# Sparse attention with gathered far keys: the gathered latents of a tile restacked by one DMA and transposed as one block

## The chip, the core and the metric

One core of one Trainium2 chip runs the kernel. The metric is device microseconds of one execution; the number for the kernel before is the median of three runs. TensorE is called PE, VectorE DVE, ScalarE ACT, GpSimd POOL and SyncE SP. SP computes nothing here: it waits on semaphores and issues DMAs, in the order of its program.

## The reference

Eight sequences of 256 tokens of width 128 go through three blocks, each followed by a layernorm of the sum with its input. The first is sparse attention, the second a retention over `ctx`, the third a mixture of 8 experts of which each token takes 2.

```python
# sparse attention; KV latent of 32, 8 heads of 64, rope part of 32
c_kv = x @ W_dkv                                   # [8, 256, 32]
I = einsum('bths,h->bts', relu(indexer scores), idx_w)
I = where(last 64 positions, +inf, I); I = where(causal, -inf, I)
_, idx = top_k(I, 96)                              # 64 near keys, 32 far keys a query
key_c, value = (c_kv @ W_uk)[idx], (c_kv @ W_uv)[idx]
key_r = pope((x @ W_kr)[idx], angles of the rank 0..95)
attn = softmax((query_c . key_c + query_r . key_r) * scale)
x = layernorm(x + (attn @ value) @ W_out)
x = layernorm(x + retention(x, ctx, ctx))          # 16 heads of 8, decay masks
# experts
p, e = top_k(softmax(x @ gate.T), 2)
x = layernorm(x + sum over the 2 of p * (relu(x @ w1[e] + b1[e]) @ w2[e] + b2[e]))
```

## The kernel before

**Steps and slots.** The work is a software pipeline. `program` walks steps -2 to 8, and in each step 20 slots; each engine runs the same walk with its own functions, so the order on every engine is the order of slots, written out by hand. In step n a slot holds a piece of stage A (indexer, keys and queries of batch n+1), of stage B (attention of batch n), of stage C (retention of batch n-1, and of batch n in the last slots) and of stage D (router of batch n-2). Stage A runs two slots ahead, so that `stage_a(13)` is in slot 11 and `stage_a(17)` in slot 15. From step 2 on, tiles of 128 sorted tokens go through their experts in the slots of `TILE_SLOTS` (`tile`). Groups of batches (0; 1, 2; 3, 4; 5, 6) share a sorted list; a group's list is made in slot 2 of the step two after its last batch (`tile_list`), and its first tile comes in slot 8 (slot 7 in step 8). After step 8 the last batch goes through all experts densely.

**Stage B, tile by tile.** A tile is 16 queries with 8 heads, 128 rows. Tiles 0 to 3 see near keys only; tiles 4 to 15, the far tiles, see 96 near and 32 gathered far keys a query. For a far tile T: in slot T-1 PE gathers the far keys' 96 components by a product with one-hot columns `oh` into bank `bG` (`gather`), and DVE scales them into `gs[:, g % 2, :]` (96 partitions, 512 columns: 16 queries by 32 far keys; g = T-4). In slot T PE makes the scores in bank `bS` (`scores`, which reads `gs`), DVE adds the mask and takes the maximum (`nmx`), ACT takes the exponential (`pp`), DVE normalises (`ppn`). The first 32 partitions of `gs` are the far keys' latents, which the weighted sum needs with the keys on partitions.

**A pass.** In the second part of each slot s PE makes a pass on bank `bM`: it waits for `m_out` of the pass before, weighs tile s-2 (`weigh`, lines 1049 and 1054, with `pts`, `ckw` and `vgs`), transposes the latents of tile s (`far_latents`: four products of a 32 by 128 block of `gs` with a 32 by 32 identity, line 847 by way of `flip`), and transposes the weights `ppn` of tile s-1 (`turn`, again line 847). The last product counts `m_full`. ACT then copies `pts`, `vgs` (line 1438) and the output `ots` out of `bM` and counts `m_out`. DVE does not overwrite `gs[:, g % 2, :]` before the pass that read it (`m_full`).

**SP's queue.** SP carries the expert weights (`wt`, 578 KB a tile, four buffers), the sorted rows (`xs`), the stored results (`expert_rows`), the inputs (`xn`, `xr`, `cn`), the outputs, and for stage A the far slots: in slot 11 it waits for DVE's `a_slot`, stores `ja` and `jb` to `far_slots`, waits for both to land (`d_put`), waits until DVE has read the old `sidx` (`o_ready`, line 550), and broadcasts 1536 KB back into `sidx`. In slot 2 of a listing step it waits for the list (`l_row`), loads three tiles' weights, waits until POOL's scatters landed (`d_sent`) and loads four tiles' rows.

Of the kernel before, what the change touches and what calls it, by code (L numbers as in the profile page):

```python
# [35 lines left out]
NT = L // TQ  # L36
T0 = WIN // TQ
# [27 lines left out]
LIST_SLOT, FIRST_SLOT = 2, 6  # L65
MEAN_LATE = 8
# [147 lines left out]
def build(nc, io, out):  # L214
    ctx = ExitStack()
    with ctx:
# [80 lines left out]
        vgs = sb("vgs", [128, 2, 128])  # L297
# [45 lines left out]
        bM = pb("bM")  # L343
# [11 lines left out]
        d_put = [sig(f"d_put{i}", 32, 1) for i in range(2)]  # L355
        d_idx = [sig(f"d_idx{i}", 16) for i in range(2)]
# [71 lines left out]
        def program(stage_a, stage_b, stage_c, stage_d, tile_list, tile, collect, summed, means, normed, dense, dense_end):  # L428

            listed = {GROUPS[g][0][-1] + 2: g for g in range(len(GROUPS))}  # L430
            for step in range(-2, NB + 1):
# [4 lines left out]
                for s in range(NS):  # L436
# [66 lines left out]
        def _(sp):  # L503
# [30 lines left out]
            def stage_a(s, i):  # L534
# [5 lines left out]
                if s == 13:  # L540
# [6 lines left out]
                    sp.dma_start(put, jb[:, :]).then_inc(d_put[i.par].sem, 16)  # L547
                    sp.wait_ge(d_put[i.par].sem, d_put[i.par].at(i.half, 32))
# [98 lines left out]
            program(stage_a, stage_b, stage_c, stage_d, tile_list, tile, collect, summed, means, normed, dense, dense_end)  # L647
# [5 lines left out]
        def _(pool):  # L653
# [146 lines left out]

            def tile(g, k, q):
                pass
# [31 lines left out]
            program(stage_a, stage_b, stage_c, stage_d, tile_list, tile, collect, summed, means, normed, dense, dense_end)  # L834
# [4 lines left out]
        def _(pe):  # L839
# [204 lines left out]
            def weigh(i, tile):  # L1044
# [7 lines left out]
                for c in range(4) if g >= 0 else ():  # L1052
                    for j in range(4):
                        last = MM(bM[32 * j:32 * j + 32, WEIGHED:WEIGHED + 32].rearrange("p (a q) -> p a q", a=2)[:, :, 4 * c:4 * c + 4],  # L1054
                                  vgs[:, g % 2, 32 * c:32 * c + 32],
# [4 lines left out]
            def stage_b(s, i):  # L1060
# [13 lines left out]
                if 1 <= s <= NT + 1:  # L1074
# [4 lines left out]
                    if T0 <= s < NT:  # L1079
                        far_latents(i, s)  # L1080
# [157 lines left out]

            def tile(g, k, q):
# [59 lines left out]
            program(stage_a, stage_b, stage_c, stage_d, tile_list, tile, collect, summed, means, normed, dense, dense_end)  # L1299
# [3 lines left out]
        def _(act):  # L1303
# [110 lines left out]
            def stage_b(s, i):  # L1414
# [15 lines left out]
                if 1 <= s <= NT + 1:  # L1430
# [6 lines left out]
                    if T0 <= s < NT:  # L1437
                        last = copy(vgs[:, s % 2, :], bM[:, LATENT:LATENT + 128])
# [58 lines left out]

            def tile(g, k, q):
# [42 lines left out]
            program(stage_a, stage_b, stage_c, stage_d, tile_list, tile, collect, summed, means, normed, dense, dense_end)  # L1541
# [4 lines left out]
        def _(dve):  # L1546
# [151 lines left out]
            def stage_b(s, i):  # L1698
# [221 lines left out]

            def tile(g, k, q):
# [64 lines left out]
            program(stage_a, stage_b, stage_c, stage_d, tile_list, tile, collect, summed, means, normed, dense, dense_end)  # L1986
# [34 lines left out]
```

## Time and profile before

| | us |
|---|---|
| three runs, median (lowest to highest) | 737.36 (731.06 to 742.05) |
| the profiled execution | 729.12 |
| its span, first to last instruction | 727.3 |
| mean granted PE clock of it | 0.884 of full |

All durations in this document come from the one profiled execution unless said otherwise. Its span lacks 1.8 us of its own time; it is 8.2 us below the median of the three runs.

### The profile page before, as it was taken

The page shows a single profiled execution, that of the slowest core. Times are in us where ns is not written, and L with a number is a line of the kernel's source. Part 1 is how long each engine was busy: PE and PEld are TensorE (multiplying, and loading weights), DVE is VectorE, ACT ScalarE, POOL GpSimd, SP SyncE. Part 2 cuts the span into 40 slices and gives each one's busy share as a digit, 9 for nine tenths or more (in the row PEclk, how much of TensorE's full clock was granted, in tenths as well). Part 3 has the DMA queues.
Part 4 walks back from the last instruction along what each step waited for, and adds up shares of the span by engine and source line. Part 5 has one row for each costly group of instructions (what it writes and reads, how often), then busy time and mean ns, then how long its engine had stood idle before and what let it go on. Part 6 is the DMA issues. An engine that isn't in the chain of part 4 may idle for free.

```text
span 727.3 us, 22796 instructions
## 1 busy us (share of the span) xinstructions
PE 614.1 (84%) x8533; PEld 473.0 (65%) x8533; DVE 479.7 (66%) x1743; ACT 368.6 (51%) x1273; POOL 273.8 (38%) x441
## 2 busy tenths in 40 slices
PE   5479969997999799969998999789967996578794
PEld 4246746674678677746677778657765776367694
DVE  1948658867885787677856986688755675323434
ACT  4444546554465575555454766454634644234442
POOL 0406513802830174149701560188723001452153
PEclk9757797898699999986899999968987999769998
DMA  5110260030315421313063415140533222348770
GB/s 156 50 60 3 71 244 2 3 112 4 127 29 186 134 79 34 103 25 126 11 202 107 122 44 175 52 150 17 181 90 111 82 82 76 131 133 267 230 211 22
DMA packets 43428, 73.47 MB, mean 101 GB/s; under 512 B 7664, under 2 KB 31544, under 8 KB 42168
## 3 DMA queue, kind: packets, MB, share of 16 engines
q1 hardware_dynamic: 41528, 68.36, 29.9%
q0 software_dynamic: 1792, 3.67, 1.7%
q8 instruction: 68, 1.11, 0.7%
q14 instruction: 40, 0.33, 0.1%
HBM read 61.69 MB, written 10.32 MB: 99 GB/s over the span
## 4 chain that ended last, share of the span: by engine, by line
PE 43%; POOL 9%; issue 9%; DVE 7%; ACT 5%; DMA 2%; POOLq 0%; DVEq 0%
PE bM L847 6%; PE bG L1006 5%; PE bH L1218 5%; PE bR L1235 4%; PE bS L1025 3%; POOL sorted_tokens L797 2%; PE bM L1049 2%; PE bM L1054 2%; PE bR L1140 2%; PE bW L1280 2%; PE bS L1022 2%; PE bC L1157 2%; ACT ht L1506 2%; PE bW L1235 1%; PE bC L847 1%
## 5 line engine op out<-in xcount | busy, mean ns | idle before, releaser
L1424 ACT ACTIVATE pp<-pp,nmx 128x224 f32<-128x224 f32 x96 | 46.5, 485 | 80.7 <-DVE nmx L1736 80.6
L1742 DVE TENSOR_TENSOR gs<-bG,rank_t 96x512 f32<-96x512 f32 x96 | 65.5, 682 | 16.6 <-PE bG L1006 16.5
L1506 ACT ACTIVATE ht<-bH,wt 128x128 f32<-128x128 f32 x192 | 54.9, 371 | 34.2 <-PE bH L1218 34.2
L1805 DVE TENSOR_TENSOR sm<-bC,cst 128x512 f32<-128x512 f32 x64 | 43.6, 681 | 30.1 <-PE bC L1157 29.5
L1436 ACT COPY pts<-bM 128x256 f32<-128x256 f32 x96 | 35.4, 369 | 54.9 <-PE bM L847 54.5
L1006 PE MATMUL bG<-oh,kspl 128*96 128x512 f32 x160 | 60.6, 462 | 0.0
L1235 PE MATMUL bR<-wt,ht 128*128 128x128 f32 x328 | 46.6, 287 | 15.4 <-DVE taken L1882 12.9
L743 POOL TENSOR_TENSOR r<-x,cst 128x256 f32<-128x256 f32 x8 | 5.8, 724 | 142.2 <-DVE x L1769 142.2
L1218 PE MATMUL bH<-xt,wt 128*128 128x128 f32 x384 | 54.7, 288 | 4.6 <-issue 2.6
L1724 DVE TENSOR_SCALAR ppn<-pp,rls 128x224 f32<-128x224 f32 (+1 forms) x128 | 49.0, 383 | 14.1 <-DVE rls L1721 0.5
L847 PE MATMUL bM<-cst,ppn 128*128 128x128 f32 (+1 forms) x224 | 56.2, 323 | 1.7 <-DVE ppn L1724 1.7
L1235 PEld LDWEIGHTS bR<-wt,ht 128*128 128x128 f32 x328 | 42.8, 198 | 20.4 <-issue 14.7
L1736 DVE CUSTOM_DVE_ANT_0 pp<-bS,cst 128x224 f32<-128x224 f32 x96 | 36.5, 381 | 28.0 <-PE bS L1025 27.9
L1218 PEld LDWEIGHTS bH<-xt,wt 128*128 128x128 f32 x384 | 50.3, 202 | 6.5 <-issue 3.3
L1157 PE MATMUL bC<-qV,kS 128*128 128x512 f32 x64 | 36.9, 577 | 12.3 <-DVE sm L1805 9.4
L1049 PEld LDWEIGHTS bM<-pts,ckw 96*32 96x32 f32 x1024 | 21.1, 113 | 39.2 <-issue 38.4
L1054 PE MATMUL bM<-pts,vgs 128*32 128x8 f32 x3072 | 46.6, 182 | 0.0
L1025 PE MATMUL bS<-gs,qall 96*32 96x128 f32 x768 | 44.2, 305 | 1.2 <-DVE gs L1742 0.2
L847 PE MATMUL bM<-cst,gs 32*128 32x32 f32 x384 | 44.2, 237 | 0.0
L797 POOL DMA_INDIRECT sorted_tokens<-x,slot x28 | 29.9, 1068 | 37.8 <-DVE slot L1911 22.6
L785 POOL DMA_INDIRECT gb<-expert_rows,slot x28 | 29.8, 1064 | 34.6 <-DMA expert_rows<-ot 27.4
L1054 PEld LDWEIGHTS bM<-pts,vgs 128*32 128x32 f32 x3072 | 42.6, 119 | 0.0
(297 smaller groups left out, 1594.7 us busy)
## 6 DMA issues: line engine op xcount, KB each, us to landing
wt<-in_experts SPq DMA_DIRECT2D x64, 578.0 KB, 4.3
sidx<-far_slots SPq DMA_DIRECT2D x8, 1536.0 KB, 6.7
xs<-sorted_tokens SPq DMA_DIRECT2D x56, 64.0 KB, 3.8
expert_rows<-ot SPq DMA_DIRECT2D x56, 64.0 KB, 3.6
sorted_tokens<-acc SPq DMA_DIRECT2D x11, 256.0 KB, 7.7
cst<-shape_constants SPq DMA_DIRECT2D x1, 1603.5 KB, 6.3
xn<-in_x SPq DMA_DIRECT2D x8, 128.0 KB, 5.5
xr<-in_x SPq DMA_DIRECT2D x8, 128.0 KB, 3.0
```

The lines of the kernel that those rows point to most:

```text
L797: nc.gpsimd.indirect_dma_start(xs_dram[g][:, :], bass.IndirectOffsetOnAxis(ap=slot[:, n, 2 * k + t:2 * k + t + 1], axis=0), x2[:, n, t, :] ...
L847: return MM(dst, src, ident[lo:lo + n, lo:lo + n], is_transpose=True, start=True, stop=True)
L1006: last = MM(w[0:96, :], table, oh[:, pair % 2, kt, SLOTS * (tile % 2):SLOTS * (tile % 2) + SLOTS], start=(n == 0), stop=(n == len(products ...
L1025: last = MM(bS[32 * c:32 * c + 32, o + 96:o + SW], qall[0:96, p, 128 * tile + 32 * c:128 * tile + 32 * c + 32], gs[:, g % 2, 128 * c:128 * ...
L1054: last = MM(bM[32 * j:32 * j + 32, WEIGHED:WEIGHED + 32].rearrange("p (a q) -> p a q", a=2)[:, :, 4 * c:4 * c + 4], vgs[:, g % 2, 32 * c:3 ...
L1157: full(MM(w[:, :], kS[:, t, g, :], qV[:, g, :, :], start=True, stop=True))
L1218: last = MM(w[:, 128 * f:128 * f + 128], wt[:, t % NW, 128 * f:128 * f + 128], xt[:, t % 2, :], start=True, stop=True)
L1235: last = MM(w[:, 0:128], ht[:, t % 2, f, :], wt[:, t % NW, W2_AT + 128 * f:W2_AT + 128 * f + 128], start=(f == 0), stop=(f == 3))
L1424: AC(pp[:, s % 2, 0:w], bS[:, 0:w] if s < T0 else pp[:, s % 2, :], ACT.Exp, scale=1.0 if s < T0 else -1.0, bias=nmx[:, s % 2:s % 2 + 1], a ...
L1506: last = AC(ht[:, t % 2, f, :], w[:, 128 * f:128 * f + 128], ACT.Relu, bias=wt[:, t % NW, FF + f:FF + f + 1])
L1724: TS(ppn[:, t % 2, 0:w], pp[:, t % 2, 0:w], rls[:, t % 2:t % 2 + 1], None, ALU.mult).then_inc(s_nrm.sem, 1)
L1742: TT(gs[:, g % 2, :].rearrange("p (t j) -> p t j", j=FAR), bG[0:96, :].rearrange("p (t j) -> p t j", j=FAR), rank_t[:, :].rearrange("p (o ...
```

## The change

The four transposes a far tile become one. A DMA by SP restacks the 32 by 512 latents of `gs` into `vstk`, 128 partitions by 128 (partition 4l + c holds latent l of column block c); PE transposes this block at once, one pass later than before (in the pass of slot T+1, ahead of the transposes of `ppn` of the same tile), and waits for the DMA (`d_lat`). ACT's copy into `vgs` moves with it and reads its source with a stride of 4, to undo the interleaving; `vgs` has one buffer in place of two. DVE waits for the DMA of tile T-2 before it overwrites `gs`, in place of the pass. SP waits for `gs` (`g_out`) and for the pass that last read `vstk` (`m_full`).

Around it SP's order changes: the wait for `d_put`, the wait for `o_ready` and the broadcast into `sidx` move from slot 11 to slot 15; the wait for the list and the three weight loads move from slot 2 to slots 4, 5 and 6, with the wait for the scatters and the four row loads in slot 5 (`fetch`). POOL's instructions and their order stay as they are.

```diff
+FETCH_SLOTS = (4, 5, 6)
-        vgs = sb("vgs", [128, 2, 128])
+        vstk, vgs = sb("vstk", [128, 2, 128]), sb("vgs", [128, 128])
+        d_lat = [sig(f"d_lat{i}", 96) for i in range(2)]
...
 # program
+                    if step in listed and s in FETCH_SLOTS:
+                        fetch(listed[step], FETCH_SLOTS.index(s))
...
 # SP, stage_a
                     sp.dma_start(put, jb[:, :]).then_inc(d_put[i.par].sem, 16)
+                if s == 17:
+                    row = slots_dram[i.par]
                     sp.wait_ge(d_put[i.par].sem, d_put[i.par].at(i.half, 32))
                     sp.wait_ge(o_ready.sem, o_ready.at(i.n - 1, 6))
...
 # SP, stage_b
+                if s == int(s) + 0.25 and T0 <= int(s) + 1 < NT:
+                    g = int(s) + 1 - T0
+                    sp.wait_ge(g_out.sem, g_out.at(i.n, g + 1))
+                    if g >= 2:
+                        sp.wait_ge(m_full.sem, m_full.at(i.n, int(s)))
+                    sp.dma_start(vstk[:, g % 2, :], gs[0:32, g % 2, :].rearrange("l (c j) -> l c j", c=4)).then_inc(d_lat[g % 2].sem, 16)
...
 # SP
             def tile_list(g):
-                sp.wait_ge(l_row.sem, l_row.at(g, 1))
-                for k in range(NW - 1):
+                pass
+            def fetch(g, k):
+                if k == 0:
+                    sp.wait_ge(l_row.sem, l_row.at(g, 1))
+                if k < NW - 1:
                     load_weights(g, k)
-                sp.wait_ge(d_sent.sem, d_sent.at(GROUPS[g][0][-1], 64))
-                for k in range(NX):
-                    load_rows(g, k)
+                if k == 1:
+                    sp.wait_ge(d_sent.sem, d_sent.at(GROUPS[g][0][-1], 64))
+                    for m in range(NX):
+                        load_rows(g, m)
...
 # PE
             def far_latents(i, tile):
                 g = tile - T0
-                for c in range(4):
-                    o = LATENT + 32 * c
-                    flip(bM[:, o:o + 32], gs[0:32, g % 2, 128 * c:128 * c + 128], 32)
+                pe.wait_ge(d_lat[g % 2].sem, d_lat[g % 2].at(i.n, 16 * (g // 2 + 1)))
+                flip(bM[:, LATENT:LATENT + 128], vstk[:, g % 2, :], 128)
...
-                    if T0 <= s < NT:
-                        far_latents(i, s)
+                    if T0 < s <= NT:
+                        far_latents(i, s - 1)
...
 # ACT, stage_b
-                    if T0 <= s < NT:
-                        last = copy(vgs[:, s % 2, :], bM[:, LATENT:LATENT + 128])
+                    if T0 < s <= NT:
+                        last = copy(vgs[:, :].rearrange("p (c l) -> p c l", c=4),
+                                    bM[:, LATENT:LATENT + 128].rearrange("p (l c) -> p c l", c=4))
...
 # DVE, stage_b, ahead of the write of gs
-                    dve.wait_ge(m_full.sem, m_full.at(i.n, s - 1))
+                    if g >= 2:
+                        dve.wait_ge(d_lat[g % 2].sem, d_lat[g % 2].at(i.n, 16 * (g // 2)))
```

PE in slot 6 of step 0, from the scores of tile 6 to the end of the pass (`oh` and `kstk` are the gather, `pts` with `ckw` and `vgs` the weighing). Before:

```order
L1022 MATMUL bS<-kd,qall 128x96 [waits s_max]
L1025 MATMUL bS<-gs,qall 32x128 [waits g_out]
L1025 MATMUL bS<-gs,qall 32x128 x3
L1006 MATMUL bG<-oh,kstk 96x512 [waits g_out]
L1049 MATMUL bM<-pts,ckw 32x32 [waits m_out]
L1049 MATMUL bM<-pts,ckw 32x32 x3
L1054 MATMUL bM<-pts,vgs 32x2x4 x16
L847 MATMUL bM<-cst,gs 128x32 x4
L847 MATMUL bM<-cst,ppn 128x128 [waits s_nrm]
L847 MATMUL bM<-cst,ppn 128x128
```

And now:

```order
L1045 MATMUL bS<-kd,qall 128x96 [waits s_max]
L1048 MATMUL bS<-gs,qall 32x128 [waits g_out]
L1048 MATMUL bS<-gs,qall 32x128 x3
L1029 MATMUL bG<-oh,kstk 96x512 [waits g_out]
L1071 MATMUL bM<-pts,ckw 32x32 [waits m_out]
L1071 MATMUL bM<-pts,ckw 32x32 x3
L1076 MATMUL bM<-pts,vgs 32x2x4 x16
L870 MATMUL bM<-cst,vstk 128x128 [waits d_lat1]
L870 MATMUL bM<-cst,ppn 128x128 [waits s_nrm]
L870 MATMUL bM<-cst,ppn 128x128
```

Nothing else moves on PE: four products of the pass become one, with a wait on a DMA.

SP in step 2, where the first group's list is made (`lrow` is the read of the list, `ISA` an address). Before:

```order
L194 TENSOR_LOAD lrow [waits l_row]
L194 ISA x8
L590 ISA
L590 DMA wt<-in_experts 128x1156
L590 ISA
L590 DMA wt<-in_experts 128x1156
L590 ISA
L590 DMA wt<-in_experts 128x1156
L581 DMA xs<-sorted_tokens 128x128 [waits d_sent]
L581 DMA xs<-sorted_tokens 128x128 x3
L545 DMA far_slots<-ja 128x32 [waits a_slot]
L547 DMA far_slots<-jb 64x32
L551 DMA sidx<-far_slots 128x6144 [waits o_ready,d_put1]
```

And the same place now, as far as the store of `jb`:

```order
L573 DMA vstk<-gs 128x1x128 [waits g_out] x2
L195 TENSOR_LOAD lrow [waits l_row]
L195 ISA x8
L605 ISA
L605 DMA wt<-in_experts 128x1156
L573 DMA vstk<-gs 128x1x128 [waits m_full,g_out]
L605 ISA
L605 DMA wt<-in_experts 128x1156
L596 DMA xs<-sorted_tokens 128x128 [waits d_sent]
L596 DMA xs<-sorted_tokens 128x128 x3
L573 DMA vstk<-gs 128x1x128 [waits m_full,g_out]
L605 ISA
...
L573 DMA vstk<-gs 128x1x128 [waits m_full,g_out] x4
L549 DMA far_slots<-ja 128x32 [waits a_slot]
L551 DMA far_slots<-jb 64x32
```

Twelve DMAs a batch stand in SP's row now, each behind a wait on DVE and, from the third, on PE, and the loads stand between them; the broadcast stands behind the twelfth.

## Rows read from the trace of the kernel before

**Rows 1.** The page, chain that ended last: shares of the span by engine, by line

```profile
PE 43%; POOL 9%; issue 9%; DVE 7%; ACT 5%; DMA 2%; POOLq 0%; DVEq 0%
PE bM L847 6%; PE bG L1006 5%; PE bH L1218 5%; PE bR L1235 4%; PE bS L1025 3%; POOL sorted_tokens L797 2%; PE bM L1049 2%; PE bM L1054 2%; PE bR L1140 2%; PE bW L1280 2%; PE bS L1022 2%; PE bC L1157 2%; ACT ht L1506 2%; PE bW L1235 1%; PE bC L847 1%
```

**Rows 2.** Pieces of that chain: start us, us, what

```profile
189.80 1.18 PE bM L847 x6
602.54 0.73 PE bM L847 x6
```

**Rows 3.** Stretches, us: PE, PEld, DVE, ACT, POOL busy (instructions), PEclk, DMA share, GB/s

```profile
251.00:269.00 18.00, 17.23 (x216) 12.84 (x215) 16.80 (x61) 13.67 (x53) 9.91 (x19) 1.00 0.41 120
269.00:300.00 31.00, 30.91 (x580) 24.32 (x578) 23.67 (x78) 19.32 (x61) 10.89 (x22) 1.00 0.19 60
473.00:496.00 23.00, 20.17 (x188) 14.16 (x187) 19.52 (x70) 11.23 (x44) 19.71 (x29) 0.65 0.36 119
331.00:343.00 12.00, 12.00 (x134) 7.93 (x133) 9.12 (x37) 4.62 (x19) 11.20 (x19) 0.50 0.24 82
366.00:378.00 12.00, 12.00 (x236) 9.89 (x225) 8.62 (x34) 6.35 (x23) 0.00 (x0) 1.00 0.59 208
```

**Rows 4.** PE in order of time, step 4, full clock: start us, us, line, out<-in

```profile
366.76 0.60 PE L847 MATMUL bW<-cst,qn 128*128 128x128 f32 x4
367.20 0.38 PE L847 MATMUL bC<-cst,rT 128*128 128x128 f32 x2
...
374.00 0.43 PE L847 MATMUL bM<-cst,gs 32*128 32x32 f32 x4
374.36 0.44 PE L847 MATMUL bM<-cst,ppn 128*128 128x128 f32 x2
```

**Rows 5.** PE in order of time, step 4, half clock

```profile
333.43 0.63 PE L847 MATMUL bM<-cst,gs 32*128 32x32 f32 x4
333.99 0.69 PE L847 MATMUL bM<-cst,ppn 128*128 128x128 f32 x2
...
340.94 1.11 PE L847 MATMUL bC<-cst,rqs 128*128 128x128 f32 x4
341.85 0.58 PE L1022 MATMUL bS<-kd,qall 128*128 128x96 f32 x2
```

**Rows 6.** Line 847 in PE's weight load: min/median/max ns, first and last start, forms

```profile
L847 PEld LDWEIGHTS bM<-cst,gs x384: 132/138/219, 59.5 to 602.6; 32*128 32x128 f32 x192
L847 PEld LDWEIGHTS bM<-cst,ppn x224: 123/142/257, 46.2 to 605.4; 128*128 128x128 f32 x96, 128*96 128x96 f32 x16
```

**Rows 7.** DMA issues: count, KB each, median us from issue to landing; last, min/median/max

```profile
wt<-in_experts SPq DMA_DIRECT2D x64, 578.0 KB, 4.3
sidx<-far_slots SPq DMA_DIRECT2D x8, 1536.0 KB, 6.7
xs<-sorted_tokens SPq DMA_DIRECT2D x56, 64.0 KB, 3.8
DMA to landing us min/median/max: 1.5/3.6/7.2
```

**Rows 8.** PE in order of time, step 0, passes of slots 13 and 15

```profile
90.69 0.44 PE L847 MATMUL bM<-cst,ppn 128*128 128x128 f32 x2
95.11 0.43 PE L847 MATMUL bM<-cst,gs 32*128 32x32 f32 x4
```

**Rows 9.** Who SP waited for: us in total, times, longest us

```profile
SPq L545 <- DVE jb L1692: 153.2, 8, 45.2
SPq L550 <- DVE oh L1713: 36.2, 7, 6.1
```

**Rows 10.** ACT by line: busy us, mean ns

```profile
L1438 ACT COPY vgs<-bM 128x128 f32<-128x128 f32 x96 | 26.0, 271 | 0.0
```

**Rows 11.** SP and POOL in step 8: start us, us, line

```profile
638.54 0.43 SPq L604 DMA_DIRECT2D expert_rows<-ot  x1
671.57 1.57 POOL L825 TENSOR_SCALAR acc<-acc,fmv,fln 128x128 f32<-128x128 f32 x2 [8.44 <-DVE fln L1762]
```

More of the change, by code:

```diff
@@ L426, in first_bank, with program @@
             return bH if g < ALONE else (bH, bG)[t % 2]
-        def program(stage_a, stage_b, stage_c, stage_d, tile_list, tile, collect, summed, means, normed, dense, dense_end):
+        def program(stage_a, stage_b, stage_c, stage_d, tile_list, fetch, tile, collect, summed, means, normed, dense, dense_end):
             listed = {GROUPS[g][0][-1] + 2: g for g in range(len(GROUPS))}
@@ L645, in dense_end @@
                 sp.dma_start(out[DENSE].rearrange("(t p) d -> p t d", p=128), accd[:, :, :]).then_inc(d_out[DENSE % 2].sem, 16)
-            program(stage_a, stage_b, stage_c, stage_d, tile_list, tile, collect, summed, means, normed, dense, dense_end)
+            program(stage_a, stage_b, stage_c, stage_d, tile_list, fetch, tile, collect, summed, means, normed, dense, dense_end)
             for s_ in d_out:
@@ L799, in tile_list, with fetch @@
                                 x2[:, n, t, :], None).then_inc(d_sent.sem, 16)
+            def fetch(g, k):
+                pass
             def tile(g, k, q):
@@ L832, in dense_end @@
                 pass
-            program(stage_a, stage_b, stage_c, stage_d, tile_list, tile, collect, summed, means, normed, dense, dense_end)
+            program(stage_a, stage_b, stage_c, stage_d, tile_list, fetch, tile, collect, summed, means, normed, dense, dense_end)
             assert (oa.k, oc.k) == (own_ga.per, own_gc.per), ("own_ga", oa.k, own_ga.per)
@@ L1054, in weigh @@
                         last = MM(bM[32 * j:32 * j + 32, WEIGHED:WEIGHED + 32].rearrange("p (a q) -> p a q", a=2)[:, :, 4 * c:4 * c + 4],
-                                  vgs[:, g % 2, 32 * c:32 * c + 32],
+                                  vgs[:, 32 * c:32 * c + 32],
                                   pts[:, 128 + 32 * c:160 + 32 * c].rearrange("p (q a b) -> p b a q", a=2, b=4)[:, j, :, :],
@@ L1237, in second, with fetch @@
                 last.then_inc(t_second.sem, 1)
+            def fetch(g, k):
+                pass
             def tile(g, k, q):
@@ L1297, in normed @@
                 pass
-            program(stage_a, stage_b, stage_c, stage_d, tile_list, tile, collect, summed, means, normed, dense, dense_end)
+            program(stage_a, stage_b, stage_c, stage_d, tile_list, fetch, tile, collect, summed, means, normed, dense, dense_end)
         @block.scalar
@@ L1496, in tile_list, with fetch @@
                 pass
+            def fetch(g, k):
+                pass
             def tile(g, k, q):
@@ L1539, in dense_end @@
                 means(DENSE)
-            program(stage_a, stage_b, stage_c, stage_d, tile_list, tile, collect, summed, means, normed, dense, dense_end)
+            program(stage_a, stage_b, stage_c, stage_d, tile_list, fetch, tile, collect, summed, means, normed, dense, dense_end)
             assert oa.k == own_aa.per and oc.k == own_ac.per, (oa.k, oc.k)
@@ L1919, in tile_list, with fetch @@
                 TS(lrow[:, g, :], owner[:, :], NE - 1.0, None, ALU.min).then_inc(l_row.sem, 1)
+            def fetch(g, k):
+                pass
             def tile(g, k, q):
@@ L1984, in dense_end @@
                     TS(accd[:, r, :], accd[:, r, :], fmv[:, r, 0:1], fln[:, 5, r:r + 1], ALU.subtract, ALU.mult).then_inc(e_ln.sem, 1)
-            program(stage_a, stage_b, stage_c, stage_d, tile_list, tile, collect, summed, means, normed, dense, dense_end)
+            program(stage_a, stage_b, stage_c, stage_d, tile_list, fetch, tile, collect, summed, means, normed, dense, dense_end)
             assert ov.k == own_va.per and oc.k == own_vc.per, (ov.k, oc.k)
```

## The prediction

> **What bounds the kernel now.** I read the chain of waits first, then busy time by stretch, then PE in order of time. The chain says which engine ends last: PE holds 43% of it, POOL and DMA together 11%, and the costliest line of all is 847 into `bM`, 6% [rows 1]. That line is two things, the four latent transposes of a far pass and the two of `ppn`; the chain shows them together, as pieces of six products, 0.73 us at full clock and up to 1.18 us at half [rows 2]. I count 55 such pieces (49 of six products, 5 of five and one of four), so some 55 of the 96 far passes lie on the chain with the instructions that the change touches.
>
> The stretches say where PE is the bound. In slots 8 to 15 of step 3 (269 to 300) PE is busy 30.91 of 31 us and DVE 23.67: nothing but PE sets the slot. In slots 3 to 7 both are nearly full: PE 17.23 and DVE 16.80 of 18 us in step 3, PE 20.17 and DVE 19.52 of 23 in step 6, where POOL is close as well with 19.71 [rows 3]. What PE gives up in slots 8 to 15 shortens the slot; in slots 4 to 7 DVE takes the bound soon after. The two short stretches of rows 3 fix the clock: 331 to 343 was granted 0.50 (1.2 GHz), 366 to 378 1.00 (2.4 GHz).
>
> **The four transposes and the one.** Ends of pipelined products are modelled, so I cost an instruction by the distance from its start to the start of what follows. At full clock the four latent transposes take 374.36 - 374.00 = 0.36 us, and four 128 by 128 transposes of `qn` take 367.20 - 366.76 = 0.44, so one of them 0.11 [rows 4]. A pass then saves 0.36 - 0.11 = 0.25 us. At half clock the four take 333.99 - 333.43 = 0.56 and four transposes of `rqs` 341.85 - 340.94 = 0.91, one of them 0.23 [rows 5]: 0.33 us saved. Of 92 groups of four that the trace shows whole, 14 are spaced by 0.56 to 0.57 and nearly all others by 0.36. So about 15 of 96 passes are at half clock: 81 x 0.25 + 15 x 0.33 = 25.2 us of PE's time go away.
>
> The rows also say why 32 columns are no cheaper than 128: loading the 32 by 128 block takes 138 ns in the median, a 128 by 128 block 142 [rows 6]. The Trainium skill (TensorE: Matmul & The Clock Gate, section LDWEIGHTS) has the same rule, the load goes by columns and not by rows, and prices a column at 1/1.2 ns, 107 ns for 128 whatever the clock. By that price three loads less in each of 96 passes would be an estimated 30.8 us; the spacing of 0.36 for four at full clock is under 4 x 107 ns, so the rows decide.
>
> **How much of it comes off the end.** From below: only the 55 pieces on the chain count, at full clock, 55 x 0.25 = 13.8 us. From above: 64 passes lie in slots 8 to 15, all bound by PE, with some 5 at half clock: 59 x 0.25 + 5 x 0.33 = 16.4 us; the other 32, in slots 4 to 7, hold 25.2 - 16.4 = 8.8 us, and with PE and DVE about equally full I let half of it through, 4.4. That gives 20.8. I take the middle, 17 us, and add 1 us for two small gains below: 18.
>
> **The DMA that is added.** Nothing like it is in the trace, a 64 KB copy from SBUF to SBUF in rows of 512 bytes. The nearest are the row loads, 64 KB in rows of 512 bytes, 3.8 us from issue to landing in the median with a 578 KB weight load just ahead of them, and the stores of `ot`, also 64 KB, 1.5 us at least, 3.6 in the median and 7.2 at most [rows 7]. I take 2 us where the queue is empty and 4 where a weight load is ahead. What it has: SP may issue it when the pass of slot T-1 has ended, and PE wants it in the pass of slot T+1. The tightest place in the trace is step 0: the pass of slot 13 ends at 90.69 + 0.44 = 91.13 and the transposes of slot 15 start at 95.11, 3.98 us [rows 8]; no weight load exists in that step. Worked out the same way for all pairs of passes, the middle one has 7.0 us. DVE wants the same landing for its next write of `gs`, at about the same time. After the change each pair of slots is shorter by about 0.5. So 2 us fits everywhere and 4 nearly everywhere: zero in the middle. If a transfer is late, PE stands ahead of the `ppn` transposes, and behind it queue the rest of the pass, `m_full`, ACT's copies and the next scores; the bounds are 0 and, if the worst landing of 7.2 met each of the ten shortest pairs (4.0 to 5.5 us, so 2 us late each), 20 us. A gain from the transfer itself is excluded.
>
> **What is moved on SP.** The wait for `oh` held SP 36.2 us in 7 times and the wait for `jb` 153.2 in 8 [rows 9]; SP was waiting in front of work that others needed later, so shortening these gives nothing by itself. They have to move, since twelve transfers a batch now stand behind them. The broadcast of 1536 KB takes 6.7 us [rows 7] and goes out in slot 15, behind the last restack; it is read in slot 1 of the next step, more than four slots later. The weights of slot 15's tile queue behind it, some 6.7 + 4.3 = 11 us until landing, and are wanted in slot 0 or later, about 13 us on: no cost, with 2 us to spare. The list's loads in slots 4 to 6 are wanted from slot 8 on; the row loads wait for the scatters before and after the change. Where SP waits for POOL (the outputs, the scatters) the restacks stand behind it: one such place is step 4, slot 8, where POOL, which ends that output, runs a slot or two behind PE; the next restack is wanted more than a slot later. Cost 0, at most 1 to 2 us.
>
> Two small gains: DVE no longer waits for the pass ahead of `gs`, and in step 8 the last store of the third group, which stood behind the list's wait until 638.54, leaves earlier, so POOL gathers earlier. But POOL then waits 8.44 us for DVE before line 825 [rows 11], so the tail stays as it is. ACT's copy keeps its 128 elements a partition, 271 ns [rows 10]; the strided read could cost up to the same again, with ACT at 19.32 of 31 us [rows 3] off the bound. These together are the 1 us, an allowance and not a sum.
>
> **The sum.** 729.1 - 18 = 711.1 us for an execution like the profiled one. That one is 8.2 below the median of three runs, so against the median: 737.4 - 18 = 719.4 us, 2.4% less. Two per cent (14.7 us) is about what a measurement of this kernel can tell from no change.
>
> **The rivals.** (a) *DVE takes the bound.* Slots 4 to 7 give nothing, and in slots 8 to 15 the tile's own chain, scores, maximum, exponential, normalisation, transposes, is near enough behind PE that half is lost: 8 us, 729. For it: DVE holds 19.52 of 23 us and 16.80 of 18 in the slots before. Against it: 23.67 of 31 there [rows 3]. Chance 0.22.
>
> (b) *The clock falls more often.* Half clock came in stretches after PE had waited for DVE in slots 3 to 7 (step 6 has 0.65, step 3 has 1.00 [rows 3]). A PE that is done sooner waits more there. A pass' six transposes cost 0.45 us more at half clock [rows 2] and a slot about twice that; 18 to 20 more half-clock slots eat the gain: 737. Chance 0.12. The reverse, the 15 half-clock passes going to full, would add 15 x 0.9 = 13 us: 706, chance 0.08.
>
> (c) *The transfer is late, and the kernel slower.* The restack and the passes form a loop: pass s-1 frees the buffer, SP issues, the transfer lands, pass s+1 follows. While landing takes less than two slots it is hidden; above, each slot is half of it. Eight slots of rows 3 take 31 us, 3.9 each, 3.65 after the change, so with 0.1 us for the semaphores it decides from about 7.1 us; at 9 us each of 96 slots would be 4.6, some 91 us above the forecast, 810; to end 2% above the median takes 0.34 us a slot, a landing of about 7.8 us, and I price the rival there: 755. For it: the weight load, the rows and a store stand in the same queue in every tile slot. The Trainium skill (DMA: Bandwidth & Descriptors, section Queues, rings and completion order) states that each DMA engine takes descriptors in ring order, so that a restack cannot pass a weight load issued ahead; the row loads' 3.8 us behind a load of 4.3 agree. Against it: the medians in rows 7 are half of that, and only six slots of a step hold a tile and a restack. Chance 0.06.
>
> **How the numbers follow.** Forecast 0.52, (a) 0.22, (b) 0.12 and 0.08, (c) 0.06. The range from 704 to 737 takes in all but (c) and the outer parts of the clock cases. The forecast's own range is 713 to 726, of which about a fifth lies above 722.6. Faster by over 2%: 0.52 x 0.8 + 0.08 = 0.50; slower: 0.06; within: 0.44.
>
> **What would show it.** In the changed kernel's profile: 96 products from `vstk` in place of 384 from `gs`, 0.11 us to the next start; PE's busy time down by 20 us or more; the slots 8 to 15 of a step shorter by about 2 us; under 3 us in all of PE waiting for the restack; landings of 2 to 4 us; DVE's share up in these slots; steps' ends and the tail from 611 on as long as before. I am wrong if PE's waits on the restack come to more than 10 us, if the mean granted clock moves by more than 0.02 from 0.884, or if slots 8 to 15 keep their length though PE has less to do.

## The result, and the profile after

The kernel after takes 712.6 us in the median of 10 runs (708.4 to 716.9), the kernel before 735.6 us in 10 runs beside it (731.1 to 744.8): ratio 0.970, 95% interval 0.966 to 0.974, a gain of some 22 us (19 to 25). The forecast was a gain of 18 from 737.4 to 719.4; 712.6 is within its range of 704 to 737, and just below the 713 to 726 that it gave to its own case. The two profiled executions differ by less, 712.65 against 729.12 us, since the profiled one of before was faster than any of those 10 runs.

Page of the kernel after: busy time by engine, then the chain that ended last, by engine and by line. Line 847 is now 870, 1006 is 1029, 1218 is 1240.

```profile
PE 588.9 (83%) x8245; PEld 451.9 (64%) x8245; DVE 479.9 (68%) x1743; ACT 365.6 (51%) x1273; POOL 277.8 (39%) x441
...
PE 41%; issue 11%; POOL 9%; DVE 8%; ACT 5%; DMA 2%; POOLq 0%; DVEq 0%
PE bH L1240 5%; PE bG L1029 4%; PE bR L1257 4%; PE bM L870 4%; PE bS L1048 2%; POOL sorted_tokens L817 2%; PE bM L1071 2%; PE bR L1162 2%; ACT qV L1503 2%; PE bM L1076 2%; PE bW L1305 2%; PE bW L1257 2%; PE bC L1179 2%; PE bS L1045 2%; POOL gb L805 2%
```

PE's busy time fell by 25.2 us, from 614.1. That this is the forecast's figure to the tenth is chance: `order_only` below, in which PE does what it did before, has 618.3. Line 870 into `bM` is no longer the costliest line of the chain (4% where line 847 had 6% [rows 1]); its pieces there are three products instead of six, and at full clock 0.48 us instead of 0.73 [rows 2]:

```profile
562.46 0.48 PE bM L870 x3
```

PE in order of time, step 4, at full clock and then at half clock (as [rows 4] and [rows 5]):

```profile
355.04 0.33 PE L870 MATMUL bM<-cst,vstk 128*128 128x128 f32 x1
355.20 0.38 PE L870 MATMUL bM<-cst,ppn 128*128 128x128 f32 x2
355.42 0.60 PE L870 MATMUL bW<-cst,qn 128*128 128x128 f32 x4
...
325.65 0.48 PE L870 MATMUL bM<-cst,vstk 128*128 128x128 f32 x1
325.92 0.64 PE L870 MATMUL bM<-cst,ppn 128*128 128x128 f32 x2
326.21 0.78 PE L1179 MATMUL bC<-qV,kS 128*128 128x512 f32 x1
```

From the first transpose to the product behind the last, a pass takes 355.42 - 355.04 = 0.38 us at full clock (326.21 - 325.65 = 0.56 at half). Before it was 374.63 - 374.00 = 0.63 (0.36 for the four, and the two of `ppn`): 0.25 us less, as worked out. The product behind the last, in the kernel before:

```profile
374.63 0.38 PE L847 MATMUL bC<-cst,x 128*128 128x128 f32 x2
```

From the block to `ppn` it is 0.16 us, not 0.11; the two of `ppn` take 355.42 - 355.20 = 0.22, where they took 0.27. So 0.05 us has moved from `ppn` to the transpose that now comes first behind the weighing, and the sum is unchanged.

The block's instructions, who waited ahead of them, and for them:

```profile
L573 SPq DMA_DIRECT2D vstk<-gs x96: 542/548/661, 55.4 to 580.7; - x96
L870 PEld LDWEIGHTS bM<-cst,vstk x96: 137/138/183, 61.4 to 585.7; 128*128 128x128 f32 x96
L870 PE MATMUL bM<-cst,vstk x96: 327/328/477, 61.4 to 585.7; 128*128 128x128 f32 x96
its engine sat idle before it (us, times) until:
who waited for it (us, times):
  DVE gs L1772: 0.5, 1
```

PE never waited for a restack, and DVE once, 0.5 us. From the start of the issue on SP to the transpose there are 3.5 us at the least, 6.3 in the median, 8.8 at most (96 pairs). SP's waits for `jb` and `oh` [rows 9] are replaced by waits for the pass and for `gs`, in front of the restacks (us in total, times, longest):

```profile
SPq L572 <- PE bM L870: 162.0, 75, 3.9
SPq L573 <- DVE gs L1772: 161.6, 44, 23.0
```

The weight loads land as before, the broadcast 0.5 us later (7.2 us instead of 6.7 [rows 7]), and ACT's strided copy, 272 ns, costs what the contiguous one did [rows 10]:

```profile
wt<-in_experts SPq DMA_DIRECT2D x64, 578.0 KB, 4.2
sidx<-far_slots SPq DMA_DIRECT2D x8, 1536.0 KB, 7.2
```

and in the view by lines:

```profile
L1463 ACT COPY vgs<-bM 128x128 f32<-128x128 f32 x96 | 26.1, 272 | 0.0
```

Stretches of the kernel after, slots 3 to 7 and 7 to 15 of step 3, as the first two of [rows 3]; then slots 3 to 7 of step 6, as the third (those of [rows 3] are rounded out to whole us; cut at the starts of the slots, they are 17.4, 30.8 and 23.2 us):

```profile
244.80:261.30 16.50, 15.81 (x205) 11.91 (x204) 15.24 (x56) 12.72 (x51) 9.14 (x18) 1.00 0.36 103
261.30:290.30 29.00, 28.67 (x554) 22.39 (x553) 23.50 (x81) 19.18 (x60) 13.35 (x23) 1.00 0.19 48
...
459.90:479.00 19.10, 15.72 (x180) 11.08 (x179) 17.03 (x64) 10.36 (x42) 16.12 (x24) 0.82 0.39 117
```

Where the time went, by steps, worked out from the start of the first product of `bS<-kd,qall` in each slot ("slots 3 to 7" is from the start of slot 3 to the start of slot 7; us, before and after):

| step | slots 0 to 3 | slots 3 to 7 | slots 7 to 15 | slot 15 to next step |
|---|---|---|---|---|
| 0 | 12.9, 12.9 | 13.0, 12.9 | 27.7, 23.4 | 8.6, 8.8 |
| 1 | 12.5, 12.6 | 15.8, 15.0 | 27.0, 25.8 | 9.9, 10.1 |
| 2 | 12.0, 11.6 | 18.4, 17.6 | 29.2, 28.2 | 12.8, 12.6 |
| 3 | 11.6, 13.0 | 17.4, 16.5 | 30.8, 29.0 | 10.2, 10.5 |
| 4 | 12.2, 12.6 | 19.7, 19.8 | 33.0, 29.8 | 12.8, 12.6 |
| 5 | 12.8, 13.1 | 17.4, 16.5 | 30.9, 29.1 | 12.8, 12.6 |
| 6 | 11.4, 13.0 | 23.2, 19.1 | 29.0, 29.9 | 11.4, 11.4 |
| 7 | 18.8, 18.4 | 15.6, 14.6 | 29.2, 27.4 | |
| sum | +3.0 | -8.5 | -14.2 | +0.1 |

From slot 15 of step 7 to the end it was 127.2 and is 130.1 us. With 0.3 us ahead of step 0 this makes up, but for rounding, the 16.5 us between the spans (727.3 - 710.8).

Steps 3, 5 and 7 show the change by itself, as their slots 3 to 15 were granted 1.00 in both executions. In each of them slots 5, 6 and 8 to 14 are 0.24 to 0.26 us shorter, which is the 0.25 us of a pass. Slot 4 is 0.37 shorter (its pass lost the four transposes and has no block, since the first block comes in slot 5), and slot 7 isn't shorter at all. `dve_wait`, `warm` and `pad256` below have the same differences in these slots. In steps 0 and 4 slots 7 to 15 gave more, 4.3 and 3.2 us, and there the granted clock rose as well, from 0.75 to 0.93 and from 0.87 to 1.00.

### The profile page after: what moved, and what is told of

Its sections match the earlier page's. It is cut to its first block, busy times and chain, and to the rows that moved or that the text cites. A ratio compares the mean times of both kernels' runs of the same rounds, so it can differ in the third digit from the quotient of the medians.

```text
span 710.8 us, 22380 instructions
## 1 busy us (share of the span) xinstructions
PE 588.9 (83%) x8245; PEld 451.9 (64%) x8245; DVE 479.9 (68%) x1743; ACT 365.6 (51%) x1273; POOL 277.8 (39%) x441
## 4 chain that ended last, share of the span: by engine, by line
PE 41%; issue 11%; POOL 9%; DVE 8%; ACT 5%; DMA 2%; POOLq 0%; DVEq 0%
PE bH L1240 5%; PE bG L1029 4%; PE bR L1257 4%; PE bM L870 4%; PE bS L1048 2%; POOL sorted_tokens L817 2%; PE bM L1071 2%; PE bR L1162 2%; ACT qV L1503 2%; PE bM L1076 2%; PE bW L1305 2%; PE bW L1257 2%; PE bC L1179 2%; PE bS L1045 2%; POOL gb L805 2%
## 5 line engine op out<-in xcount | busy, mean ns | idle before, releaser
L1772 DVE TENSOR_TENSOR gs<-bG,rank_t 96x512 f32<-96x512 f32 x96 | 65.4, 681 | 12.6 <-PE bG L1029 11.8
L1240 PE MATMUL bH<-xt,wt 128*128 128x128 f32 x384 | 57.9, 300 | 6.2 <-issue 4.2
L1257 PE MATMUL bR<-wt,ht 128*128 128x128 f32 x328 | 50.1, 302 | 15.4 <-DVE taken L1912 12.9
L1753 DVE TENSOR_SCALAR ppn<-pp,rls 128x224 f32<-128x224 f32 (+1 forms) x128 | 50.1, 391 | 14.8 <-DVE rls L1750 0.9
L1257 PEld LDWEIGHTS bR<-wt,ht 128*128 128x128 f32 x328 | 45.8, 211 | 20.6 <-issue 14.7
L1240 PEld LDWEIGHTS bH<-xt,wt 128*128 128x128 f32 x384 | 53.8, 214 | 7.8 <-issue 4.6
L1029 PE MATMUL bG<-oh,kspl 128*96 128x512 f32 x160 | 58.6, 449 | 0.0
L870 PE MATMUL bM<-cst,ppn 128*128 128x128 f32 (+1 forms) x224 | 50.4, 296 | 2.9 <-DVE ppn L1753 2.7
L1461 ACT COPY pts<-bM 128x256 f32<-128x256 f32 x96 | 35.1, 366 | 31.6 <-PE bM L870 30.8
L1179 PE MATMUL bC<-qV,kS 128*128 128x512 f32 x64 | 37.0, 578 | 15.5 <-DVE sm L1835 10.6
L817 POOL DMA_INDIRECT sorted_tokens<-x,slot x28 | 29.9, 1068 | 41.8 <-DVE slot L1941 26.7
L1765 DVE CUSTOM_DVE_ANT_0 pp<-bS,cst 128x224 f32<-128x224 f32 x96 | 36.3, 378 | 12.3 <-PE bS L1048 12.2
L1048 PE MATMUL bS<-gs,qall 96*32 96x128 f32 x768 | 42.7, 296 | 2.0
L1045 PE MATMUL bS<-kd,qall 128*128 128x96 f32 x192 | 38.6, 285 | 5.1 <-DVE nmx L1765 5.0
L1503 ACT ACTIVATE qV<-bC,cst 128x512 fp32r<-128x512 f32 x64 | 38.7, 688 | 5.1 <-PE bC L870 5.0
```

The source lines that it names most:

```text
L870: return MM(dst, src, ident[lo:lo + n, lo:lo + n], is_transpose=True, start=True, stop=True)
L1029: last = MM(w[0:96, :], table, oh[:, pair % 2, kt, SLOTS * (tile % 2):SLOTS * (tile % 2) + SLOTS], start=(n == 0), stop=(n == len(products ...
L1045: MM(bS[:, o:o + 96], q, kd[:, p, k0:k0 + 96], start=True, stop=True, skip_group_check=True)
L1048: last = MM(bS[32 * c:32 * c + 32, o + 96:o + SW], qall[0:96, p, 128 * tile + 32 * c:128 * tile + 32 * c + 32], gs[:, g % 2, 128 * c:128 * ...
L1179: full(MM(w[:, :], kS[:, t, g, :], qV[:, g, :, :], start=True, stop=True))
L1240: last = MM(w[:, 128 * f:128 * f + 128], wt[:, t % NW, 128 * f:128 * f + 128], xt[:, t % 2, :], start=True, stop=True)
```

## The experiments

Ratios are to the kernel before, run on the same chip; the kernel after has 0.970. A difference from it of less than some 4 us can't be told from none. Code is shortened; `...` stands for what is left out.

### Is it the block, SP's order, or both?

`order_only`: the kernel before with the new order on SP, the four transposes kept.

```
+                if s == 17:                 # the broadcast goes out in slot 15
                     ...
-            def tile_list(g): ...           # in slot 2: waits, weights and rows of a list
+            def fetch(g, k): ...            # the same in slots 4 to 6
```

> The kernel before with the new order on SP alone (broadcast in slot 15, a list's loads in slots 4 to 6), and still four transposes a far pass. My theory, that the whole gain is PE's work left out of the pass: the ratio to the kernel before is 1.00, within 0.5% (732 to 739 us at a median of 735.5). Rival, that freeing SP from its long waits for the list and the slots gives part of the gain itself, by earlier loads and stores: 0.99 or less, and if it were all of it 0.97.

736.9 us (10 runs), ratio 1.001 (0.996 to 1.006). SP's order by itself gives nothing that can be measured.

`stack_only`: the kernel after with these two hunks undone.

> The kernel after, with SP's order of the kernel before: the broadcast goes out in slot 11 and the list's loads in slot 2. If the move is needed, the restacks of the far slots stand behind the wait for the list in slot 2 (SP waited 36.2 us in 7 times there) and behind a 1536 KB transfer of some 7 us in slot 11: PE waits for the restack up to some 5 us in slots 3 to 5 and 1 to 4 us in slots 11 and 12 of a step, 2 to 9 us a step, 12 to 50 us in all over 6 to 7 steps, so 725 to 760 us. Rival, that the move is not needed as the restacks have two slots of time: 712 to 715 us.

734.7 us (10 runs), ratio 0.999 (0.994 to 1.004): the whole gain is gone, though PE's busy time is 589.9 us, as in the kernel after. (The 36.2 us in the expectation are SP's wait for `oh` [rows 9]; the wait for the list, line 194 before, was 64.1 us in 4 times.) The block in `stack_only`: who waited (us, times), and the landing of those that were waited for:

```profile
  DMA vstk<-gs: 38.9, 14
who waited for it (us, times):
  PEld bM L865: 19.9, 7
  PE bM L865: 19.1, 7
  DVE gs L1767: 18.9, 10
...
DMA to landing us min/median/max: 2.1/2.1/7.4
```

SP and PE of `stack_only` in order of time, step 4, and SP's waits for the scatters (us in total, times, longest):

```profile
339.06 0.56 SPq L570 DMA_DIRECT2D vstk<-gs  x1
...
341.18 0.47 PE L865 MATMUL bM<-cst,vstk 128*128 128x128 f32 x1 [4.45 <-DMA vstk<-gs]
...
SPq L593 <- DMA sorted_tokens<-x,slot: 28.2, 4, 8.0
```

PE stood 19.1 us for the restack (each wait is listed for PEld and PE, so one of the two counts), 12.0 of them in slot 5 of steps 2, 4 and 6, the rest in slot 13 of steps 0, 1, 3 and 6. In step 4 SP stood behind the scatters of the list and issued the restack at 339.06; an undisturbed one lands in 2.1 us, and 341.18 is just that. The transfer is quick; it was issued late.

`stack_list`: the kernel after with only the broadcast back in slot 11.

```
-                if s == 17:
-
-                    row = slots_dram[i.par]
```

> The kernel after with only the list's loads in slots 4 to 6; the broadcast goes out in slot 11 as in the kernel before. With both left in place PE stood 12 us for the restack in slot 5 of steps 2, 4 and 6 and some 7 us in slot 13 of steps 0, 1 and 6. If the two moves are needed each by itself, the waits in slot 13 stay and those in slot 5 go: 719 to 724 us. Rival, that the whole 22 us lost there came from the list: 712 to 715 us; or from the broadcast: 730 us or more.

720.2 us (4 runs), ratio 0.981 (0.974 to 0.988), as expected. The waits in slot 5 are gone; 6.2 us in slot 13 stay. By the ratios the list's move is worth 0.018, some 13 us, and the broadcast's 0.011, some 8, each to within about 6. SP and then PE in step 0 of `stack_list`:

```profile
81.48 0.34 SPq L555 DMA_DIRECT2D sidx<-far_slots  x1
81.91 0.56 SPq L570 DMA_DIRECT2D vstk<-gs  x1
...
88.78 0.33 PE L867 MATMUL bM<-cst,vstk 128*128 128x128 f32 x1 [3.29 <-DMA vstk<-gs]
```

Behind the 1536 KB broadcast the same 64 KB take 88.78 - 81.91 = 6.9 us. The mechanism of rival (c) is real, then, and the changed kernel avoids it by its order. The Trainium skill (DMA: Bandwidth & Descriptors, section Queues, rings and completion order) states that each DMA engine consumes the descriptors of a queue in order, though a later one may finish its write first. This pair of rows agrees with the order.

### In which slots does PE's time count?

Three further transposes of the same block in the passes of tiles 8 to 15 (`dup_late`), and in those of tiles 4 to 7 (`dup_early`):

```
                 flip(bM[:, LATENT:LATENT + 128], vstk[:, g % 2, :], 128)
+                for _ in range(3 if tile >= 8 else 0):     # dup_early: tile < 8
+                    flip(bM[:, LATENT:LATENT + 128], vstk[:, g % 2, :], 128)
```

> The kernel after, with three further transposes of the same block in the 64 far passes of tiles 8 and above, 3 x 0.11 = 0.33 us of PE a pass at full clock, 21 us in all. These slots run at full clock in the kernel after (the half-clock time in them is 4.7 us). My theory, PE alone sets them: all of it comes back, 731 to 735 us, ratio 0.995 to 1.00. Rival, that a busier PE is also granted more clock, as the same addition in the earlier slots cost nothing: 712 to 722 us.

730.6 us (10 runs), ratio 0.997 (0.994 to 1.000): 0.027 above the kernel after, 18 to 20 of the 21 us. PE in step 3 of `dup_late` in order of time, and the stretch of slots 7 to 15 of that step:

```profile
285.72 0.65 PE L870 MATMUL bM<-cst,vstk 128*128 128x128 f32 x4
286.21 0.38 PE L870 MATMUL bM<-cst,ppn 128*128 128x128 f32 x2
```

```profile
268.20:299.20 31.00, 30.66 (x573) 24.40 (x572) 23.79 (x81) 19.24 (x61) 13.32 (x23) 1.00 0.17 45
```

Three more take 0.49 - 0.16 = 0.33 us, 0.11 each, and the stretch of 29.0 us became 31.0: slots 9 to 14 longer by 0.31 to 0.34 each. In slots 9 to 14 PE alone sets the time, one for one.

> The kernel after, with three further transposes of the same block in the 32 far passes of tiles below 8 (8 batches of 4 passes), 3 x 0.11 = 0.33 us of PE a pass at full clock, 10.6 us in all (more at half clock). By the forecast's term, half of it comes off the end in these slots as DVE is about as full: 5 us, 718 us, ratio 0.976. By what the windows of the kernel after show (slots 3 to 7 of step 3 shorter by 0.9 of 1.0): all of it, 10 to 12 us, 723 to 725 us, ratio 0.984. If DVE alone set these slots: 713 us.

710.6 us (4 runs), ratio 0.967 (0.962 to 0.971): no loss that can be measured, where I had expected 5 or 10. But at full clock PE does set slots 5 and 6, each 0.32 to 0.33 longer in steps 3, 5 and 7; slots 3 to 7 of step 3 went from 16.5 to 17.2:

```profile
244.30:261.50 17.20, 16.43 (x211) 12.55 (x210) 15.93 (x58) 12.92 (x51) 9.69 (x19) 1.00 0.35 100
```

In steps 3, 5 and 7 that and slot 8 make about 1 us a step, as in step 4; in steps 2 and 6 the same slots took 17.0 and 19.1 us against 17.6 and 19.1, and the added work disappeared. So about 4 of 10.6 us came through, and were given back elsewhere in this execution: slots 7 to 15 of step 6 are 2.0 us shorter than in the kernel after (slot 9 was granted 1.00, not 0.65), and the end 4.1 (126.0 us from slot 15 of step 7, not 130.1).

### Rivals: DVE let go earlier, and the clock

`dve_wait`: DVE waits for the pass ahead of `gs` as before.

```
                 if T0 <= s + 1 < NT:
                     g = s + 1 - T0
+                    dve.wait_ge(m_full.sem, m_full.at(i.n, s - 1))
```

> The kernel after, where DVE waits for the pass of the slot before ahead of gs again, as it did in the kernel before. My theory, that PE's work left out is the gain: the same time as the kernel after, ratio 0.97 (711 to 716 us). Rival, that slots 4 to 7 gave nearly all of their saving because DVE was let go one pass earlier there (38 waits of PE's gather ahead of gs before, 27 after): 4 to 8 us of the gain are lost, 717 to 721 us, ratio 0.975 to 0.98.

714.0 us (4 runs), ratio 0.970 (0.963 to 0.977): that freedom is worth nothing that can be measured.

`warm`: ten transposes of a constant where PE waits for the second scores of the retention between slots 3 and 4.

```
+                    if u == 1 and i.n in (1, 3, 5):
+                        pe.wait_ge(m_out.sem, m_out.at(i.n + 1, 3))
+                        for _ in range(10):
+                            flip(bM[:, LATENT:LATENT + 128], ident[:, :], 128)
```

> The kernel after, with ten transposes of a constant put into the stretch where PE waits for the first mask product of a step (2.6, 2.0 and 1.6 us in steps 4, 6 and 2, between slots 3 and 4), behind which it was granted half clock in slots 4 to 6. If the half clock there comes from PE standing idle just before, the clock stays at full and some of the 35 us at half clock in slots 4 to 7 goes: 706 to 710 us. If it comes from elsewhere, 712 to 716 us, as the added 1.1 us a step delay the product by 0 to 0.5 us.

713.3 us (4 runs), ratio 0.974 (0.968 to 0.980): no gain. Slots 3 to 7 of step 4, of the kernel after:

```profile
313.40:333.20 19.80, 17.22 (x171) 11.29 (x170) 18.09 (x67) 9.86 (x39) 17.03 (x24) 0.66 0.42 119
```

and of `warm`:

```profile
315.60:334.90 19.30, 16.19 (x182) 10.76 (x181) 18.09 (x65) 9.18 (x38) 16.75 (x24) 0.85 0.44 124
```

The granted clock rose from 0.66 to 0.85, slots 4 and 5 ran at 1.00 instead of 0.50, and the stretch lost only 0.5 us: DVE is busy 18.09 of 19.3 us. In step 2 slots 4 and 5 rose to 1.00 too (from 0.62 and 0.50), and slots 3 to 7 took 18.3 us instead of 17.6. So the half clock there did follow PE's idle time, as rival (b) said, and in step 4 it costs next to nothing, as DVE sets these slots. The expectation had the clock right and the time wrong.

### How much room has the transfer?

A load of 256 KB (`pad256`) or 576 KB (`pad576`) ahead of each restack:

```
+                    if i.n > 0 or g > 0:
+                        sp.wait_ge(d_pad.sem, d_pad.at(i.n, 16 * g))   # the load of the tile before
+                    sp.dma_start(vpad[:, :], io["experts"][0][:, 0:512]).then_inc(d_pad.sem, 16)
                     sp.dma_start(vstk[:, g % 2, :], ...)
```

> The kernel after with a 256 KB load of the experts' weights into a buffer that nothing reads, issued just ahead of each restack, and no wait of SP between the two: the restack lands later, and SP is held only by its one more issue (about 0.6 us). By the forecast's budget (two slots, 7.0 us in the middle, 3.98 at the tightest) a landing of some 4 us is hidden: 712 to 718 us. Rival, from the kernel with two transfers one behind the other (763 us): the slack is used up at 4 us whatever holds SP, 740 to 765 us.

714.9 us (4 runs), ratio 0.972 (0.963 to 0.981); PE waited 2.7 us in 4 times: hidden. SP was held after all, 66.9 us in 35 times, for the load of the tile before.

> The same with a 576 KB load ahead of each restack, as large as the weight load of a tile (4.2 us to its landing): 6 to 7 us to the landing of the restack, 10 in the slots of a tile, where two such loads are ahead. By the loop that decides from about 7.1 us PE waits in the tile slots (six to eight of a step): 725 to 760 us. If the slack is used up at 4 us: over 780 us.

777.1 us (4 runs), ratio 1.062 (1.054 to 1.071). PE waited 50.1 us for restacks, in 46 times. In `pad576`, the landing of the restacks waited for, and SP's largest wait (us in total, times, longest):

```profile
DMA to landing us min/median/max: 3.5/3.9/5.7
```

```profile
SPq L576 <- DMA vpad<-in_experts: 219.5, 83, 4.9
```

This one says less than I meant it to: SP waited 219.5 us for the load of the tile before, a loop of its own, with 3.9 us from issue to landing and the two issues in every far slot. It shows what lateness costs, not where the room ends.

`hop2` and `hop3`: the restack as two or three transfers one behind the other, SP waiting between them.

```
+                    for h in range(1):                                 # hop3: 2
+                        sp.dma_start(vhop[:, h, :], src).then_inc(d_hop.sem, 16)
+                        sp.wait_ge(d_hop.sem, ...)
+                        src = vhop[:, h, :]
+                    sp.dma_start(vstk[:, g % 2, :], src).then_inc(d_lat[g % 2].sem, 16)
```

> The kernel after, with the restack made of two transfers one behind the other through a further buffer, SP waiting for the first. An undisturbed one landed in 2.1 us, so the block is there about 2.2 us later and SP stands some 2 us more a restack. By the loop of the late transfer (it decides from a landing of about 7.1 us) the 4.3 us are hidden nearly everywhere: 712 to 718 us. Rival, that the two slots are already used up where a weight load stands ahead: 725 us or more.

762.7 us (4 runs), ratio 1.042 (1.035 to 1.049): my forecast failed. SP in `hop2` in order of time, step 3:

```profile
290.74 0.59 SPq L577 DMA_DIRECT2D vhop<-gs  x1
292.90 0.47 SPq L580 DMA_DIRECT2D vstk<-vhop  x1
```

Waits of PE and of SP in `hop2` (us in total, times, longest):

```profile
PE bM L877 <- DMA vstk<-vhop: 35.7, 30, 3.0
SPq L580 <- DMA vhop<-gs: 187.8, 94, 4.4
```

The first transfer takes 292.90 - 290.74 = 2.2 us to the next issue, the second lands in 1.8: 4.0 in an empty queue; the longest wait for a first one was 4.4. PE waited in 30 passes. In the kernel after the room is 6.3 us in the median, but 3.5 at the least, and 4.6 or less in a tenth of the passes; a loop over average slots, as I had put it, is no guide to that.

> The kernel after, with the restack made of three transfers, each behind the other: some 6.5 us to the last landing in an empty queue, 8 to 10 behind a weight load. By the loop it is past the point of 7.1 us in the tile slots and near it elsewhere: PE waits for the restack in most of the 64 late passes, 0.5 to 1.5 us each, 740 to 800 us, slower than the kernel before. Rival, that the transfers are hidden anyway: under 720 us.

925.4 us (4 runs), ratio 1.261 (1.251 to 1.270), far above: SP itself is now the loop, since its two waits of 183.2 / 95 = 1.9 and 148.8 / 96 = 1.6 us and three issues of 0.6, 0.5 and 0.5 make 5 us in each far slot, where a slot of step 3 has 29.0 / 8 = 3.6. In both kernels a late restack and a held SP come together, so their parts are not told apart here. In `stack_list` SP wasn't held between the two, and there a landing of 6.9 us made PE wait 3.29.

### What a transpose is priced by

`cols4`: four further transposes of 32 columns each (128 rows) ahead of the block's one.

```
+                for c in range(4):
+                    flip(bM[0:32, LATENT:LATENT + 128], vstk[:, g % 2, 32 * c:32 * c + 32], 128)
                 flip(bM[:, LATENT:LATENT + 128], vstk[:, g % 2, :], 128)
```

> The kernel after with four further transposes ahead of each restack's one, each of 128 rows by 32 columns of the same block. If the price of a transpose goes with the columns that are loaded as weights, each takes about a quarter of the 0.11 us of a whole block, 0.12 us for the four, 7 us on the 64 late passes: 720 us. If it goes with the columns streamed or with the instruction, each costs as much as a block or as a latent transpose of the kernel before, 0.36 to 0.44 us for the four: 735 us.

728.9 us (8 runs), ratio 0.998 (0.993 to 1.002), between the two times of the expectation; the spacing decides. PE in `cols4` in order of time, step 4, and its weight loads of the block:

```profile
365.27 0.72 PE L870 MATMUL bM<-cst,vstk 128*32 128x128 f32 x5
365.83 0.38 PE L870 MATMUL bM<-cst,ppn 128*128 128x128 f32 x2
```

```profile
L870 PEld LDWEIGHTS bM<-cst,vstk x480: 93/97/231, 61.1 to 605.4; 128*32 128x32 f32 x128, 128*128 128x128 f32 x32
```

Five take 0.56 us, so the four small ones 0.56 - 0.16 = 0.40, 0.10 each. The load of 32 columns is shorter in the record (97 ns against 138), but the next product starts hardly sooner. It is 0.09 us for 32 rows by 128 columns [rows 4], 0.10 for 128 by 32, 0.11 for 128 by 128: among these three the price is nearly one per transpose. Two readings of that stay open. By the forms in the rows each of the three has 128 columns either loaded (`32*128`, which streams 32) or streamed (`128*32`, which streams 128), so a price by the larger of the two counts fits as well. No run has a small transpose with both at 32.

## Why the forecast was right, and where it was not

**The four and the one.** 0.25 us a pass at full clock: as forecast, and found again slot by slot in steps 3, 5 and 7. The reason given beside it is not shown. I had said the loaded columns make the 32 by 128 block as dear as the 128 by 128 one; `cols4` loads 32 columns and pays nearly the same, so loaded columns alone do not set the price, and whether they set it for the four is open. The Trainium skill (TensorE: Matmul & The Clock Gate, section LDWEIGHTS) lets the load scale with columns; the load records do shorten, the spacing of these products hardly does.

**How much of it comes off the end.** This is the term that was mis-sized. I took 17 us, the middle between the pieces on the chain (13.8) and the count by slots (20.8). The count by slots was the better one. For the late slots it had 16.4; the table shows 14.2 for slots 7 to 15, and `dup_late` that PE's time there counts at 85 to 95%. The 14.2 is in part luck of the clock, more in steps 0 and 4 and less in step 6; at full clock it is 1.8 us a step. For slots 4 to 7 I let half of 8.8 through, 4.4; the table shows 8.5, of which 4.1 are step 6, where the stretch was granted 0.65 before and 0.82 after. These 4.1 belong to the block (`order_only` had 23.2 us there, `dve_wait`, `dup_early`, `dup_late` and `warm` 18.9 to 19.1), but by which way they come isn't shown. Without step 6 it is 4.4, and not by "half everywhere": at full clock (steps 3, 5, 7) PE's saving came through whole in slots 4 to 6 though DVE was at 16.80 of 18 us, while in step 4, where DVE sets the stretch, nothing did. If all 8 steps gave what steps 3, 5 and 7 give in slots 4 to 14, 0.87 + 7 x 0.25 = 2.6 us, it would be 21 us (an estimate), near the 22 measured. A chain shows one path; where PE is full, as in slots 8 to 15, the work of passes off it counts as well.

**Transfer and SP at nothing.** Right for the changed kernel: PE waited 0 us. Its trace lists no landing of a restack; in `stack_only` an undisturbed one took 2.1 us, the 2 of the forecast. But zero depends on the order: `stack_only` loses all of the gain without it. The room I gave, 3.98 at the tightest and 7.0 in the middle, was measured as 3.5 and 6.3.

**Small gains and tail.** I allowed 1 us for DVE's earlier start and an earlier store. `dve_wait` shows nothing for the first; the second was not tried. The tail was 2.9 us longer in the profiled execution, not as before; that isn't the change's doing, as `order_only` has 129.9 us there. It goes with the granted clock of the stretch: 126.0, 127.2, 129.9 and 130.2 us at 0.90, 0.89, 0.86 and 0.86 (`dup_early`, before, `order_only`, after).

**The rivals.** (a), DVE takes the bound, holds in slots 3 to 7 of step 4, not in 8 to 15, where DVE rose from 76% of the stretch to 81%. (b) went the other way in part: the mean granted clock was 0.897 over the runs of the kernel after, and 0.878, 0.885 and 0.886 over the three sets of runs of the kernel before beside the experiments. In the profiled pair it gave in step 6 and in slots 8 to 10 of steps 0 and 4 (slots 9 and 10 of step 4 were granted 0.59 and 0.75 before, 1.00 after) and took back some 3 us in slots 0 to 3 and 2.9 in the tail. How much of the 22 us is the clock's is not settled; no kernel here changes the clock alone and moves the time. Two things speak against a large part: the full 0.25 us a slot where both were granted 1.00, and the executions of the kernel after themselves, which took 711.4 us at 0.886 and 716.9 at 0.916. For it speaks that in two of the three sets of the kernel before the runs at a higher clock tend to be the shorter ones. (c) set its point too high: 7.1 us of landing was the loop of average slots. In `stack_list` 6.9 us made PE wait 3.29, and `hop2` loses 50 us with 4.0 in an empty queue, though SP's own waits are in that.

None of the three signs of being wrong came up: PE's waits on the restack were 0, the mean granted clock moved by 0.013 from 0.884, and slots 7 to 15 became 1.8 us shorter a step.

## What to carry to other kernels

A saving on a full engine is to be counted by the slots that it sets, at the clock that they run at, not by the pieces that the chain happens to show. When a small transfer joins an in-order queue, what stands ahead of it (waits first, then large transfers) decides its price: the same block was worth 22 us or nothing by the place of two other jobs. And room for a transfer is to be read pair by pair, the shortest pairs first, since the average hides those that will be late.

## What the runs showed of the hardware

Transposes of 32 by 128, 128 by 32 and 128 by 128 in f32 start 0.09, 0.10 and 0.11 us apart at full clock. A 64 KB copy from SBUF to SBUF in rows of 512 bytes landed in 1.8 us (`hop2`, partition to partition) to 2.1 us (the restack in `stack_only`) in an empty queue, and in 6.9 us behind 1536 KB. More work on PE can cost less than its length: `cols4` adds 96 x 0.40 = 38 us to PE and ended 16 us later (728.9 against 712.6; 21 by the ratios), at a mean granted clock of 0.918 in its 8 runs against 0.897. At full clock nothing was hidden, as slots 9 to 14 of its step 3 are 0.38 to 0.40 us longer each; that its clock makes up the difference is argued, not shown.
